# Attention in a fused kernel: the probability-value products placed between the two halves of the scores

**Profiler page.** How to read it: one execution, slowest core, us unless ns; L and a number is a source line. 1 busy time by engine, 2 the same in 40 slices (tenths; PEclk the granted TensorE clock), 3 DMA queues, 4 the chain that set the end, 5 groups by cost and what they waited for, 6 DMA issues and landing times. The chain is left out here.

```text
span 1307.4 us, 37651 instructions
## 1 busy us (share of the span) xinstructions
PE 1079.4 (83%) x14072; PEld 586.4 (45%) x14072; DVE 931.1 (71%) x2546; ACT 637.0 (49%) x761; POOL 347.5 (27%) x448
## 2 busy tenths in 40 slices
PE   3937056887899999999899999899999999889380
PEld 3836033443344444444444444444444443579270
DVE  4625065788899989999899999899998970256150
ACT  1211011221467767767667767566766779622010
POOL 1648525522110110101101101101111110116486
PEclk9569578999799999999999999999999999985595
DMA  9756444443250120120120020030021000151564
GB/s 314 243 187 96 55 148 145 161 153 129 80 181 6 49 71 3 46 74 3 36 81 8 29 85 10 16 89 19 12 81 30 5 3 2 41 193 70 182 68 56
DMA packets 88310, 106.66 MB, mean 82 GB/s; under 512 B 23624, under 2 KB 77601, under 8 KB 87848
## 3 DMA queue, kind: packets, MB, share of 16 engines
q1 hardware_dynamic: 74752, 87.17, 20.5%
q0 software_dynamic: 12288, 16.22, 7.2%
q10 hardware_dynamic: 1088, 0.79, 0.2%
HBM read 53.94 MB, written 50.86 MB: 80 GB/s over the span
## 5 line engine op out<-in xcount | busy, mean ns | idle before, releaser
L953 ACT ACTIVATE at_e<-at_s 128x1024 f32<-128x1024 f32 (+3 forms) x640 | 540.8, 896 | 247.0 <-PE at_s L1149 246.3
L529 DVE TENSOR_REDUCE pm<-at_b 128x1 f32<-128x512 f32 x714 | 467.9, 685 | 38.9 <-PE at_b L518 37.8
L518 PE MATMUL at_b<-k,q 96*32 96x512 bf16 (+3 forms) x4704 | 388.2, 355 | 15.6 <-DVE pm L530 5.9
L1149 PE MATMUL at_s<-q,k 99*32 99x512 bf16 (+3 forms) x5120 | 352.3, 350 | 12.5 <-issue 6.8
L1112 PE MATMUL at_o<-at_e,v 128*32 128x512 f32 (+3 forms) x2560 | 300.1, 531 | 1.0 <-POOL at_e L926 1.0
L518 PEld LDWEIGHTS at_b<-k,q 96*32 96x32 bf16 x4704 | 130.6, 95 | 266.8 <-DVE pm L529 124.9
L926 POOL TENSOR_SCALAR_AFFINE_SELECT at_e<-at_e 128x256 f32<-128x256 f32 x256 | 102.7, 408 | 510.0 <-ACT at_e L953 506.8
L530 DVE CUSTOM_DVE_ANT_0 at_junk<-at_b,maskneg 128x128 bf16<-128x128 f32 (+1 forms) x462 | 220.5, 484 | 18.6 <-PE at_b L518 13.7
L1149 PEld LDWEIGHTS at_s<-q,k 99*32 99x32 bf16 x5120 | 134.0, 97 | 119.6 <-ACT at_e L953 30.9
L1112 PEld LDWEIGHTS at_o<-at_e,v 128*32 128x32 f32 x2560 | 82.8, 111 | 41.2 <-POOL at_e L926 4.2
L351 DVE TENSOR_TENSOR f_ye<-f_yp,f_be 128x512 f32<-128x512 f32 x32 | 22.1, 690 | 77.4 <-PE f_yp L492 64.4
(11 more groups left out here) (118 smaller groups left out, 942.1 us busy)
## 6 DMA issues: line engine op xcount, KB each, us to landing
slots<-empty SPq DMA_DIRECT2D x16, 516.0 KB, 8.8
f_xe<-slots SPq DMA_DIRECT2D x16, 516.0 KB, 7.2
q_parts<-pr_parts SPq DMA_DIRECT2D x8, 768.0 KB, 5.5
k_parts<-pr_parts SPq DMA_DIRECT2D x8, 768.0 KB, 3.7
q<-q_parts SPq DMA_DIRECT2D x32, 192.0 KB
k<-k_parts SPq DMA_DIRECT2D x32, 192.0 KB
X<-x SPq DMA_DIRECT2D x4, 1024.0 KB, 10.0
sum<-X SPq DMA_DIRECT2D x1, 4096.0 KB, 14.5
```

Source lines behind the costliest of these rows:

```text
L518: last = pe.matmul(bank[q:q + cols, 0:width], m.Q[s][0:ROWS, w, h, t % BT * P + q:t % BT * P + q + cols], m.K[s][0:ROWS, c, h, 0:width], s ...
L529: return nc.vector.tensor_reduce(out, bank[:, 0:width], AX.X, ALU.max)
L953: nc.scalar.activation(ex[n % ERING][:, 2 * half:2 * half + 2, off:WIN], score[half][:, :, off:WIN], ACT.Exp).then_inc(exp_done, 1)
L1149: last = pe.matmul(score[half][k:k + COLS, h, off:WIN], K[s][:, kb // BT, hh, key:key + COLS], Q[s][:, w, hh, off:WIN], start=True, stop=True)
```

**Timings so far.**

| | before |
|---|---|
| median of 3 runs | 1316.08 us |
| profiled execution, time | 1309.21 us |
| profiled execution, span | 1307.4 us |
| TensorE matmul busy | 1079.4 us (83%) |
| VectorE busy | 931.1 us (71%) |
| ScalarE busy | 637.0 us (49%) |
| GpSimd busy | 347.5 us (27%) |
| mean granted TensorE clock | 0.904 |

**Task.**

```python
x = x + 0.5 * ffn(layernorm(x), wg, W, b)      # top-1 of 8 experts, capacity T/8
x = x + attention(layernorm(x), Wq, Wkv, Wo)
x = x + 0.5 * ffn(layernorm(x), wg, W, b)

# attention, per batch and head
q = (x @ Wq.T) * dh ** (-0.5)
k, v = split(x @ Wkv.T)
sim = where(causal_mask, -max_float, q @ k.T)
m = max(sim, axis=-1)
e = exp(sim - m)
out = (e @ v) / (sum(e) + eps)
return out @ Wo.T
```

**Modification.** The products of the unit before are issued inside the loop over the halves, after the first half and the first job, and no longer after the second half and the second job. The work and the number of waits stay as they are.

```diff
                         last.then_inc(scores_ready, 1)
                         if todo:
                             job(*todo.pop(0))
-                    if n == 1:
-                        pe.wait_ge(v_laid, g + 1)
-                    if n:
-                        pv(g, s, n - 1)
-                    elif not first(g):
-                        pv(g - 1, 1 - s, NU - 1)
+                        if half == 0:
+                            if n == 1:
+                                pe.wait_ge(v_laid, g + 1)
+                            if n:
+                                pv(g, s, n - 1)
+                            elif not first(g):
+                                pv(g - 1, 1 - s, NU - 1)
                     while todo:
                         job(*todo.pop(0))
```

**Predicted.** The prediction took TensorE and VectorE as both close to full in the attention. 224 full-width units losing 0.15 to 0.35 us each at the banks add 34 to 78 us: 1365 us, range 1332 to 1400.

**After the run.** Slower: a run takes 9.9% more time than it did.

| | before | after |
|---|---|---|
| median | 1316.55 us (4 runs) | 1446.74 us (4 runs, 1445.6 to 1448.66) |
| ratio | | 1.0991 (95% interval 1.0957 to 1.1025) |
| profiled span | 1307.4 us | 1446.9 us |
| mean granted TensorE clock | 0.904 | 0.907 |

The kernel became slower, as forecast, by 130 us and not by the 49 us forecast; the time lies above the range of 1332 to 1400 us. The granted clock is nearly the same, so it explains nothing. The profiled run of before was a short one (1309.2 us), so differences between the two traces come out some us larger than the 130 us between the medians.

What follows compares the result with a forecast made beforehand.

Steps and rivals of the forecast that it cites:

- the banks: Attention, full-width units: chunks 1.51 us apart, then three or more in a row for three banks; costs 34 to 78 us.
- What bounds the attention: Attention stage: TensorE 697.70 and VectorE 657.64 us busy of 720 us, so neither has room to catch up.
- the 2.9 us of the sum: Full-width units: the next unit's first chunk waits for its bank until about 2.9 us, against 2.60 us per unit.
- the move of the second half: TensorE order in attention: products and second half placed together, chunk distance 0.22 + 0.86 + 0.43 = 1.51 us, before 1.08.
- a possible gain: Attention: second half later after its exponentials, TensorE's 22 us unbusy shrinks by a third, about 1308 us; faster 0.12.

**Why the prediction was right in its direction and too small.**

**The main cause of the measured outcome is that the new order makes TensorE wait in two places. It waits for chunk banks: with the chunks alone bunched, the kernel took 54 us more. And it waits in a circle through the exponential, and the mask where there is one: with only those products moved that read masked exponentials, it took 53 us more, and 19 units that have neither mask nor chunks lost another 10.5 us.** By the traces, the units that issue such products (16 of the 40 of a group, called masked units here) lost 65.8 us over the 8 groups and the 24 others, the unmasked units, 68.6 us, as the sum of the times from one unit's first exponential to the next one's. The prediction had the banks and missed the circle.

**What bounds the attention: right for most of it.** TensorE and VectorE were said to be both nearly full, without room to catch up. The attention grew by 134 us between the traces and the span by 139.5 us, so nothing was caught up. In the last of the eight groups, though, VectorE was not full in the kernel before: it was busy for 32.32 of the 81 us from 1040 to 1121 us. The sum for the banks had counted that group's units too.

**The banks: right, and within the size that was named.** The prediction put the distance between two chunks at 1.51 us instead of 1.08, found three banks too few for that and for the chunks in a row, and priced it at 34 to 78 us. With the order of before and only the chunks bunched in this way, the kernel took 1369.0 us against 1315.4, 54 us more, and TensorE was idle for 47.8 us before chunks instead of 15.6. With the change made only in the unmasked units it took 1378.9 us, 63 us more, but of those 10.5 us come from the circle. With the change in the unmasked units and the reads of the chunks cut to 256 columns at most, it lost 38 us instead of 63. Two units of four full chunks came out at 2.70 us, under the 2.9 us of the sum, and units of five took up to 3.5 us.

The Trainium skill, Perfetto Trace Analysis, section Optimization Strategy, says that the same gap coming again and again on the engine that should be saturated can mean too few buffers for the next tile. The trace agrees: TensorE stands idle for 47.2 us before chunks with the change, of which 38.9 us until VectorE has read a bank. The buffers are no fewer than before, though; the order asks more of them.

**The step that failed: the move of the second half was counted as a distance and not as a dependency.** The prediction summed only what lies between two chunks. It named the wait for the exponentials once, as a possible gain, "while the second half no longer comes so soon after the exponentials it waits for". In fact the products need those same exponentials, and their mask besides, and now stand ahead of the second half. So the second half of one unit waits for products, they for the mask, it for the exponential, and that for the second half of the unit before. In narrow units this circle takes 2.32 us where a unit took 1.4 us. With the change made for masked products alone the kernel took 1368.4 us, 53 us more than before; with the mask left out as well it was 19 us over its kernel before. TensorE's matmuls were idle for 1.0 us until the mask before, and for 33.2 us after. In full-width units the circle through the exponential takes 2.60 us: that is no more than a unit of four chunks took before, but the 19 units without chunks, which had taken 39.0 us together, took 49.5 us in it. The prediction priced only the 28 full-width units of a group, by their banks, and left the rest at nothing, while the masked units carry half of the loss. Had the circle of the masked units been summed, 53 us more would have made about 1418 us.

**Why restoring the distance between the chunks did not help.** With one chunk put between products and second half, the order leaves no full-width chunks over 1.08 us apart. TensorE's idle time before chunks went back from 47.2 to 15.0 us, and the kernel still took 1439.6 us. The unmasked units took only 26 us less than with the change, 42 us more than before, and the masked ones 19 us more, because the chunk lengthened the circle: in seven of the eight groups two full-width units of four full chunks took 2.82 us each, which fits one chunk of 0.22 us more than the 2.60 us of the circle. By its time alone, that run would have suggested that the banks play no part; only the kernel with the change in one kind of unit at a time kept the two causes apart.

**A third, smaller wait.** In the first units of a window the products need ScalarE's copy of the last window's sums out of PSUM, which ScalarE makes after that unit's exponentials. Coming earlier, the products meet it: with the change in the unmasked units alone TensorE's matmuls waited 6.7 us for the copy, against none before, and its weight loads 14.7 us against 1.0. Some of it is lost time: the second unit of the second window took 2.36 us before, 2.82 us with the change and 2.40 us with the chunks alone bunched. How much it comes to over all units was not measured. The change in unmasked units alone and that in masked units alone add up to 116 us of the 130, and the 14 us between are not assigned.

**What to carry to other kernels.**

Before moving work within the program order of an engine, write down for each piece what it waits for and what waits behind it, and close the circles through the other engines: a piece that waits for the latest result of another engine, put ahead of the piece that feeds that engine, turns two independent waits into one circle, and its length must fit into the shortest step, not the mean one. Here 2.60 us was no more than a unit with four chunks took, and longer than nearly all units without chunks. Count also how many results of the moved pieces come in a row against the number of their buffers, and how long the engine that empties them is left without any. When two kinds of steps differ in their waits, make the change in one kind at a time before judging a cure.

**What the runs showed of the hardware.**

By the distance between starts TensorE had no gap in a full-width unit, although each matmul looks longer than its share. In the kernel before eight score matmuls of 382 ns mean, which write 32 partitions each, held TensorE for 0.43 us (725.27 less 724.18, less three chunks of 0.22 us). The Trainium skill, TensorEngine Tiling (Array Packing), section Key Properties, says that different tiles can load weights and multiply in parallel; the trace agrees with these 0.43 us for eight matmuls.

A wait of weight loads is not a wait of TensorE. Weight loads before the scores show 145.0 us of idle time after the change with the mark "issue" (27.6 us before), in stretches of about 0.31 us behind the products, while the matmuls there start back to back (products at 768.38, second half at 769.24, the same 0.86 us as in the kernel before). That figure looks like the largest new wait on TensorE, and it costs nothing. The waits in the matmuls' own row are real, but they show only part of the loss: from the first exponential of the attention to the last unit's, TensorE's unbusy time grew from 26 to 97 us, while that stretch grew from 784 to 919 us. The rest hides in modelled matmul spans that overlap less.
